# Gate and up projections of the second batch as seven block products with stored weight sums

## The chip, the cores and the metric

The kernel runs on one core of a Trainium2 chip. The metric is the device time of one execution in microseconds (us), as the median of several runs. Engines: TensorE (PE) multiplies into PSUM banks, VectorE (DVE) and ScalarE (ACT) read those banks and work element by element, GpSimd (POOL) works on SBUF only, SyncE (SP) issues the transfers. Each engine follows its own instruction list in order, and semaphores hold it back until the work that it needs is there.

## What is computed

One layer: attention with linear state, then a gated feed-forward with 2:4 sparsity. The change is in the feed-forward of the second of two batches; the reference for it, cut to what matters:

```python
h = jax.nn.silu(jnp.einsum('bsh,hi->bsi', x, w_gate)) * jnp.einsum('bsh,hi->bsi', x, w_up)
h_sparse = _sparsify_2to4(h)      # of each 4 neighbours keep the 2 of largest magnitude
return jnp.einsum('bsi,ih->bsh', h_sparse, w_down)
```

Here b is 2, s is 1024, h is 512 and i is 2048, all in float32.

## The kernel before

Every product of two float32 matrices is done in three passes on TensorE: each operand is split into a rounded part ("hi", made by an ACT cast) and the rest ("lo", made by a subtraction on POOL or DVE), and `three` issues hi·hi, lo·hi and hi·lo, each a 128x128 by 128x512 matmul.

The feed-forward runs in 64 beats, `slot_f(n)`, n from 0 to 63; 0 to 31 belong to the first batch, 32 to 63 to the second. A unit is 8 beats: 512 of the 2048 hidden features, held as four rows of 128, for two halves of 512 tokens. One beat makes one row for one half: `gate(n)` (four contraction blocks times three passes, 12 matmuls, into a bank of `psG`), one down product `down(y)` (12 matmuls, `psO` or `psD`, the two halves of `bank_od`), and the up projection (12 matmuls, a bank of `psU`). `down_at(n)` puts down product y at beat y+6 for n below 60; one stands at beat 61, and nine follow from beat 64.

Behind TensorE, per beat: ACT takes silu of the gate bank, DVE multiplies it with the up bank into `hidden`, ACT takes the magnitude (`ab`). After every fourth beat DVE ranks the four rows (`pair`, three passes each, then `keep_two`: ten masks and four products with a mask), ACT casts the four masked rows, POOL makes the lows of rows 0 and 1, and DVE those of rows 2 and 3 (for the last group, `d == STEPS - 1`, DVE all four). The down products of that group wait for these (`low_landed`). DVE also adds each finished down bank to `Y`.

Weights come through `stage` in the order of `PLAN`: SP loads, ACT casts, POOL subtracts, three beats or more ahead of their use. The order on each engine is the written order of its own `slot_f`; nothing is scheduled by a tool. The core of the beat on TensorE:

```python
if n > 0:
    gate(n)
if y is not None:
    down(y)
split_wait(g, ("u", u, j))
g.wait_ge(dve_h, n - 1)
project(psU[n % 2], 4 + j, half).then_inc(pe_u, 1)
```

## Time and profile before

| | |
|---|---|
| median of 3 runs | 1196.28 us (1195.75 to 1196.78) |
| span of the profiled execution, first to last instruction | 1194.3 us |
| between that span and the median | 1.98 us |
| TensorE busy | 1183.0 us, 99% of the span |
| DVE, ACT, POOL busy | 762.5, 497.5, 493.6 us |
| mean DMA | 80 GB/s |

The profile gives the span of its execution and no other time for it; the median of the runs lies 1.98 us above. Matmuls are pipelined: a row shows one as 0.39 us long, but the next starts 0.23 us after it, and the distance of starts is what one costs. An engine's busy time says little alone; what counts is which engine another one waits for.

### The profile page before, as it was taken

Reading aid. Unit: us, or ns where it says so; the run is one execution under the profiler, and the core shown is the slowest. Engines: PE = TensorE matmul, PEld = TensorE weight load, DVE = VectorE, ACT = ScalarE, POOL = GpSimd, SP = SyncE. Lnnn points to the kernel's source line nnn. Section 1 sums busy time; section 2 is a strip of 40 time slices with the busy share of each in tenths; the row PEclk is TensorE's granted clock in tenths of the full one; section 3 lists DMA queues with packets and bytes.
Section 4 is the critical chain, followed back from the end, with each engine's and each line's share of the span. In section 5 each row is a group of like instructions: output and inputs, shape, how many; then the busy total and the mean of one; then the engine's idle time right before and its main releaser. Section 6 shows DMA issues by size and latency. Waiting matters only on the chain.

```text
span 1194.3 us, 16009 instructions
## 1 busy us (share of the span) xinstructions
PE 1183.0 (99%) x5958; PEld 998.5 (84%) x5958; DVE 762.5 (64%) x1300; ACT 497.5 (42%) x981; POOL 493.6 (41%) x399
## 2 busy tenths in 40 slices
PE   9999999999999999999999999999999999999997
PEld 7888888888888888888888888888888888888885
DVE  8944756756664456666665476676567765555568
ACT  5534444544544345455355443433333342333322
POOL 6421533515555125244245444443425552334313
PEclk9999999999999999999999999999999999999998
DMA  7221323323534214133143222211103231212111
GB/s 225 80 78 52 102 72 80 89 49 80 146 98 141 58 47 131 47 87 94 30 124 102 97 80 71 71 62 45 62 12 105 97 98 45 62 44 62 45 44 71
DMA packets 58222, 95.03 MB, mean 80 GB/s; under 512 B 6944, under 2 KB 15392, under 8 KB 58144
## 3 DMA queue, kind: packets, MB, share of 16 engines
q1 hardware_dynamic: 58144, 94.01, 27.2%
q8 instruction: 47, 0.77, 0.3%
q14 instruction: 31, 0.25, 0.1%
HBM read 67.24 MB, written 11.53 MB: 66 GB/s over the span
## 4 chain that ended last, share of the span: by engine, by line
PE 95%; DVE 3%; DMA 0%; issue 0%; POOL 0%; ACT 0%; SPq 0%; DVEq 0%
PE bank_q L567 10%; PE bank_q L565 10%; PE bank_q L566 10%; PE bank_y L567 5%; PE bank_y L566 5%; PE bank_y L565 5%; PE bank_od L724 5%; PE bank_od L565 4%; PE bank_od L566 4%; PE bank_od L567 4%; PE bank_od L727 4%; PE bank_t L567 4%; PE bank_t L565 4%; PE bank_t L566 4%; PE bank_s L565 4%; PE bank_s L566 4%
## 5 line engine op out<-in xcount | busy, mean ns | idle before, releaser
L565 PE MATMUL bank_q<-x_hi,w_hi 128*128 128x512 f32 x432 | 172.9, 400 | 0.0
L1339 POOL TENSOR_TENSOR w_lo<-stage,w_hi 128x512 fp32r<-128x512 f32 x80 | 109.3, 1376 | 147.9 <-ACT w_hi L891 147.2
L567 PE MATMUL bank_q<-x_lo,w_hi 128*128 128x512 f32 x432 | 168.9, 391 | 0.0
L566 PE MATMUL bank_q<-x_hi,w_lo 128*128 128x512 f32 x432 | 168.3, 390 | 0.0
L1339 POOL TENSOR_TENSOR big_lo<-hidden,big_hi 128x512 fp32r<-128x512 f32 x30 | 69.0, 2321 | 188.5 <-ACT big_hi L1006 188.5
L1339 POOL TENSOR_TENSOR big_lo<-q_rows,big_hi 128x1024 fp32r<-128x1024 f32 x31 | 74.0, 2386 | 117.2 <-ACT big_hi L930 117.2
L997 ACT ACTIVATE scratch<-hidden 128x512 f32<-128x512 f32 x64 | 40.6, 634 | 176.2 <-DVE hidden L1255 176.2
L567 PE MATMUL bank_y<-wout_lo,a_hi 128*128 128x512 f32 x256 | 100.0, 391 | 0.0
L565 PE MATMUL bank_y<-wout_hi,a_hi 128*128 128x512 f32 x256 | 99.8, 390 | 0.0
L566 PE MATMUL bank_y<-wout_hi,a_lo 128*128 128x512 f32 x256 | 99.8, 390 | 0.0
L567 PEld LDWEIGHTS bank_q<-x_lo,w_hi 128*128 128x128 f32 x432 | 81.1, 188 | 17.6
L724 PE MATMUL bank_od<-v_rows,scratch 128*128 128x130 f32 x512 | 95.2, 275 | 0.0
L566 PEld LDWEIGHTS bank_q<-x_hi,w_lo 128*128 128x128 f32 x432 | 81.3, 188 | 15.4
L565 PEld LDWEIGHTS bank_q<-x_hi,w_hi 128*128 128x128 f32 x432 | 81.2, 188 | 15.3
L959 ACT ACTIVATE scratch<-bank_od,small 128x128 f32<-128x128 f32 x256 | 73.5, 374 | 42.1 <-DVE small L1161 42.1
L727 PE MATMUL bank_od<-st_rows,q_rows 128*128 128x130 f32 x448 | 86.6, 275 | 0.0
L1339 POOL TENSOR_TENSOR wout_lo<-stage,wout_hi 128x512 fp32r<-128x512 f32 x44 | 67.2, 1552 | 42.3 <-ACT wout_hi L891 42.3
L971 ACT CAST a_hi<-bank_s 128x512 fp32r<-128x512 f32 x64 | 37.6, 587 | 111.6 <-PE bank_s L689 111.6
L724 PEld LDWEIGHTS bank_od<-v_rows,scratch 128*128 128x128 f32 x512 | 79.1, 191 | 3.7
L1344 POOL TENSOR_TENSOR small<-small 128x1 f32<-128x1 f32 x64 | 38.0, 593 | 86.4 <-DVE small L1072 85.8
L1271 DVE TENSOR_TENSOR y_acc<-bank_od,y_acc 128x512 f32<-128x512 f32 x42 | 28.8, 685 | 63.7 <-PE bank_od L567 63.7
L727 PEld LDWEIGHTS bank_od<-st_rows,q_rows 128*128 128x128 f32 x448 | 67.5, 190 | 0.0
(333 smaller groups left out, 2987.3 us busy)
## 6 DMA issues: line engine op xcount, KB each, us to landing
q_rows<-scratch SPq DMA_DIRECT2D x116, 128.0 KB, 2.3
x_rows<-x SPq DMA_DIRECT2D x48, 256.0 KB, 2.9
stage<-wq SPq DMA_DIRECT2D x32, 256.0 KB, 2.7
stage<-wo SPq DMA_DIRECT2D x32, 256.0 KB, 2.7
stage<-wg SPq DMA_DIRECT2D x32, 256.0 KB, 2.6
stage<-wu SPq DMA_DIRECT2D x32, 256.0 KB, 2.8
stage<-wd SPq DMA_DIRECT2D x32, 256.0 KB, 2.6
x<-x_rows SPq DMA_DIRECT2D x16, 256.0 KB, 2.4
```

The lines of the kernel that those rows point to most:

```text
L565: pe.matmul(ps, whi, xhi, start=first, stop=False, skip_group_check=True)
L566: pe.matmul(ps, wlo, xhi, start=False, stop=False, skip_group_check=True)
L567: return pe.matmul(ps, whi, xlo, start=False, stop=last, skip_group_check=True)
L724: ins = pe.matmul(o, Sf[:, h * P:(h + 1) * P], Vr[:, c, :], start=True, stop=first, skip_group_check=True)
L727: ins = pe.matmul(o, Q[:, (2 * p + h // 2) % 4, h % 2, t], St[:, :], start=False, stop=True, skip_group_check=True)
L959: act.activation(Tn[:, h * P:(h + 1) * P], sums[:, h // 2, h % 2, 0:P], ACT.Identity, scale=share[:, h:h + 1]).then_inc(act_a, 1)
L971: copy(Ah[:, :, :].rearrange("p h t -> p (h t)"), psS[:, :]).then_inc(act_ah, 1)
L997: act.activation(ab[:, i, :], hid[:, i, :], ACT.Abs).then_inc(act_ab, 1)
L1271: dve.tensor_tensor(Y[:, t, :], down_bank(y), Y[:, t, :], ALU.add).then_inc(dve_yf, 1)
L1339: return pool.tensor_tensor(dst, full, hi.bitcast(F32), ALU.subtract)
L1344: pool.tensor_tensor(rstd[q % 4], mv[q % 4][:, 1:2], mhalf, ALU.pow).then_inc(pool_rs, 1)
```

## The change

For beats 32 to 63 the two token halves are taken together with pairs of weight rows and pairs of contraction halves, as 2x2 block matrices, and multiplied with seven block products in place of eight (the Winograd form of Strassen's scheme). Four beats form a quad k (0 to 7): two weight rows of a unit for both halves, gate and up. One block product is two contraction blocks times three passes: 6 matmuls. The PE functions `products_12`, `products_67`, `products_5` and `products_34` are the four beats of a quad; gX, gY, uX, uY are four banks. Products that several results need stay in a bank: ACT copies the bank (`keep_sums`) while TensorE goes on accumulating into it, and DVE adds the other bank to the copy (`gate_sum`, `up_sum`). A beat's down product stands between its gate and its up products; `down_beat` gives its beat: for y of 32 to 51 later than before, and 52 to 55 all at beat 64, four downs in a row ahead of the eight of beats 65 to 72.

The sums of weight blocks are made in beats 0 to 20 of the first batch (`sum_weights` on DVE, four passes of 128x256 in each of 16 rounds, a cast on ACT, a subtraction on POOL), stored to device memory (`s_keep`), and loaded back split, straight into a ring of five weight buffers (`load_unit`). The sums of token blocks (`combine_x`, ten passes of 128x1024) are made in beats 28 to 31. Of the seven weight units of a quad, numbers 0, 1 and 6 are unsummed: these are loaded whole, cast by ACT (`split_unit`) and subtracted by POOL, and TensorE waits for them in `unit_wait`. The turning of the second batch's rows moves from beats 8 to 22 to beats 13 to 26. The last group of hidden rows has no special path any more: POOL makes its lows of rows 0 and 1.

```diff
+def down_beat(y):
+    if y < EDGE:
+        return y + 6
+    if y >= LAST:
+        return y + 9
+    return SLOTS if y > 51 else 8 * (y // 8) + 11 + min(y % 8, 6)
+
+
+def add_beat(y):
+    n = down_beat(y)
+    return n if n >= SLOTS or n < EDGE else n + 1
...
+def quad_of(n):
+    return (n - EDGE) // 4, n % 4
+
+
+def unit_free(v):
+    k, j = v // 7, v % 7
+    return ("g", "u", "g", "u", "g", "u", "u")[j], 6 * k + (2, 2, 4, 4, 5, 5, 6)[j]
...
-MID_1 = [8, 10, 12, 14, 16, 18, 20, 22]
+MID_1 = [13, 15, 17, 19, 22, 24, 25, 26]
...
+            def load_unit(v):
+                k, j = v // 7, v % 7
+                i = v % RING
+                if v < RING:
+                    g.wait_ge(pe_u if v == 4 else pe_g, EDGE - 3 + v % 4)
+                else:
+                    side, count = unit_free(v - RING)
+                    g.wait_ge(pe_ux if side == "u" else pe_gx, count)
+                if j < 2:
+                    for half in HALVES:
+                        sp.dma_start(ring_lo[:, i, half], (wu if j else wg)[k // 2, 2 * (k % 2)][:, half]
+                                     ).then_inc(ld_r[i], 16)
+                elif j < 6:
+                    sums_kept(g, 2)
+                    sums_kept(g, 3)
+                    sp.dma_start(w_hi[:, i, :].bitcast(F32), s_keep[2 * k + j % 2, 0, j // 4]).then_inc(ld_r[i], 16)
+                    sp.dma_start(w_lo[:, i, :].bitcast(F32), s_keep[2 * k + j % 2, 1, j // 4]).then_inc(ld_r[i], 16)
+                else:
+                    for up in range(2):
+                        sp.dma_start(ring_lo[:, i, HALVES[up]], (wu if up else wg)[k // 2, 2 * (k % 2) + 1][:, HALVES[1]]
+                                     ).then_inc(ld_r[i], 16)
...
+            def product(ps, v, side, of, first):
+                wh, wl = w_hi[:, v % RING, HALVES[side]], w_lo[:, v % RING, HALVES[side]]
+                for kk in range(2):
+                    c = slice(kk * P, kk * P + P)
+                    ins = three(ps, wh[:, c], wl[:, c], of[0][:, kk, :], of[1][:, kk, :], first and kk == 0, kk == 1)
+                return ins
+
...
+            def products_12(k, downs):
+                v = 7 * k
+                unit_wait(v)
+                g.wait_ge(dve_xl, len(TURNS))
+                if k:
+                    g.wait_ge(act_s, 4 * k - 1)
+                else:
+                    g.wait_ge(act_sg, EDGE - 1)
+                product(gX, v, 0, B11, True).then_inc(pe_gx, 1)
+                if k:
+                    g.wait_ge(dve_cg, 3 * k)
+                else:
+                    g.wait_ge(dve_h, EDGE)
+                product(gY, v, 1, B21, True).then_inc(pe_gx, 1)
+                for y in downs:
+                    down(y)
+                unit_wait(v + 1)
+                if k:
+                    g.wait_ge(dve_hx, 4 * k - 1)
+                product(uX, v + 1, 0, B11, True).then_inc(pe_ux, 1)
+                if k:
+                    g.wait_ge(dve_cu, 3 * k)
+                product(uY, v + 1, 1, B21, True).then_inc(pe_ux, 1)
+
...
+            def products_5(k, downs):
+                v = 7 * k
+                unit_wait(v + 4)
+                g.wait_ge(act_n, 6 * k + 3)
+                product(gX, v + 4, 1, T1, False).then_inc(pe_gx, 1)
+                for y in downs:
+                    down(y)
+                unit_wait(v + 5)
+                g.wait_ge(act_n, 6 * k + 4)
+                product(uX, v + 5, 1, T1, False).then_inc(pe_ux, 1)
+
+            def products_34(k, downs):
+                v = 7 * k
+                g.wait_ge(act_n, 6 * k + 5)
+                product(gX, v + 4, 0, B22, False).then_inc(pe_gx, 1)
+                g.wait_ge(dve_cg, 3 * k + 2)
+                g.wait_ge(pool_t, 4)
+                unit_wait(v + 6)
+                product(gY, v + 6, 0, T4, False).then_inc(pe_gx, 1)
+                for y in downs:
+                    down(y)
+                g.wait_ge(act_n, 6 * k + 6)
+                product(uX, v + 5, 0, B22, False).then_inc(pe_ux, 1)
+                g.wait_ge(dve_cu, 3 * k + 2)
+                product(uY, v + 6, 1, T4, False).then_inc(pe_ux, 1)
 
             def slot_a(s):
...
+                elif n < SLOTS:
+                    k, beat = quad_of(n)
+                    (products_12, products_67, products_5, products_34)[beat](k, downs_at(n))
...
+            def keep_sums(k, i):
+                u, h = NU + k // 2, i // 2
+                row = 2 * (k % 2) + (i > 0)
+                g.wait_ge(pe_gx, 6 * k + (1, 3, 4)[i])
+                g.wait_ge(dve_hx, 4 * k - (1, 0, 2)[i])
+                g.wait_ge(pe_at, SLOTS)
+                g.wait_ge(pe_pv, SLOTS)
+                copy(gates[(0, 2, 1)[i]], gX).then_inc(act_n, 1)
+                hid1_free(g, u, row, h)
+                g.wait_ge(pe_ux, 6 * k + (1, 3, 4)[i])
+                copy(hid1(u, row, h), uX).then_inc(act_n, 1)
...
+            def split_hidden(d):
+                for i in range(4):
+                    g.wait_ge(dve_hs, 4 * d + i + 1)
+                    g.wait_ge(pe_d, 4 * (d - 1))
+                    copy(hidden(d)[0][:, i, :], hid1(d // 2, i, d % 2)).then_inc(act_hh, 1)
...
+                if EDGE <= n < SLOTS:
+                    k, beat = quad_of(n)
+                    v, late = k // 2, k % 2
+                    if beat == 0:
+                        if not late and v:
+                            absolute(v - 1, 1, 0)
+                        if k:
+                            keep_sums(k, 0)
+                        silu(k, 0)
+                        if late:
+                            absolute(v, 0, 1)
+                    if beat == 1:
+                        keep_sums(k, 1)
+                        if v:
+                            split_hidden(2 * (NU + v - 1) + late)
+                        if n == EDGE + 1:
+                            cast_t(3)
+                    if beat == 2:
+                        keep_sums(k, 2)
+                        silu(k, 1)
+                        split_unit(7 * k + 6)
+                        if late:
+                            absolute(v, 0, 0)
+                        elif v:
+                            absolute(v - 1, 1, 1)
+                    if beat == 3:
+                        silu(k, 2)
+                        silu(k, 3)
+                        if k + 1 < QUADS:
+                            split_unit(7 * k + 7)
+                            split_unit(7 * k + 8)
+                if n == SLOTS:
+                    absolute(NU - 1, 1, 0)
...
+            def sum_weights(r):
+                two, three = [sum_raw(r)[:, 0, half] for half in HALVES]
+                four, one = [sum_raw(r)[:, 1, half] for half in HALVES]
+                g.wait_ge(ld_s[sum_buffer(r)], 32 * (sum_uses(r) + 1))
+                dve.tensor_tensor(one, three, one, ALU.add).then_inc(dve_s1, 1)
+                dve.tensor_tensor(three, two, three, ALU.subtract)
+                g.wait_ge(dve_s1, 2 * r + 1)
+                dve.tensor_tensor(two, one, two, ALU.subtract).then_inc(dve_s1, 1)
+                g.wait_ge(dve_s1, 2 * r + 2)
+                dve.tensor_tensor(four, four, two, ALU.subtract).then_inc(dve_ss, 1)
...
+            def keep_masks(v, h):
+                own = 8 * (2 * v + h)
+                g.wait_ge(dve_pr, pair_number(v, 1, h) + 1)
...
+            def gate_sum(k, i):
+                to = gates[i]
+                g.wait_ge(act_n, 6 * k + (1, 5, 3)[i])
+                g.wait_ge(pe_gx, 6 * k + (2, 4, 6)[i])
+                dve.tensor_tensor(to, to, gY, ALU.add).then_inc(dve_cg, 1)
...
+                    if beat == 1:
+                        gated(k, 0)
+                        for y in downs:
+                            add_down(y)
+                        if v:
+                            keep_rows(v - 1, late)
+                            hidden_lows(v - 1, late)
+                        if late:
+                            pair_1(v, 0, 1)
+                    if beat == 2:
+                        gate_sum(k, 1)
+                        for y in downs:
+                            add_down(y)
+                        up_sum(k, 1)
+                        if late:
+                            pair_1(v, 0, 0)
+                    if beat == 3:
+                        gated(k, 1)
+                        for y in downs:
+                            add_down(y)
+                        if v and not late:
+                            pair_1(v - 1, 1, 1)
+                        gate_sum(k, 2)
+                        gated(k, 2)
+                        up_sum(k, 2)
+                if n == SLOTS:
+                    pair_1(NU - 1, 1, 0)
+                    add_down(downs[0])
+                    keep_masks(NU - 1, 0)
+                    add_down(downs[1])
+                    keep_rows(NU - 1, 0)
+                    hidden_lows(NU - 1, 0)
+                    for y in downs[2:]:
+                        add_down(y)
+                if n == SLOTS + 1:
+                    pair_1(NU - 1, 1, 1)
+                    keep_masks(NU - 1, 1)
```

ACT, second batch before: the list of one stretch of beats 56 and 57 (`w_hi`, `u_hi`: gate and up weights of the last unit; `d_hi`: a down weight; `ab` and the silu results lie in `scratch`).

```order
L1006 CAST big_hi<-hidden 128x512 [waits dve_hs] x4
L891 CAST w_hi<-stage 128x512 [waits ld_w2]
L891 CAST u_hi<-stage 128x512 [waits pe_u,ld_w3]
L891 CAST d_hi<-stage 128x512 [waits ld_w0]
L997 ACTIVATE scratch<-hidden 128x512 [waits dve_rank,dve_h]
L1001 ACTIVATE scratch<-bank_s 128x512 [waits pe_g]
```

ACT, the change, beats 49 to 51 (second to fourth of quad 4): L1321 and L1324 are the copies of gX and uX in `keep_sums`, L1339 the casts of the masked rows, L1312 and L1309 silu, L1299 `split_unit`.

```order
L1321 COPY scratch<-bank_q 128x512 [waits pe_gx]
L1324 COPY hid_g<-bank_q 128x512 [waits pe_ux,pool_hl]
L1339 CAST big_hi<-hidden 128x512 [waits pe_d,dve_hs]
L1339 CAST big_hi<-hidden 128x512 [waits dve_hs]
L1339 CAST big_hi<-stage 128x512 [waits dve_hs] x2
L1321 COPY scratch<-bank_q 128x512 [waits pe_gx]
L1324 COPY hid_g<-bank_q 128x512 [waits pe_ux,pool_hl]
L1312 ACTIVATE scratch<-scratch 128x512 [waits dve_cg]
L1299 CAST w_hi<-w_lo_ld 128x512 [waits ld_r4]
```

The casts of the masked rows now stand behind a copy of an up bank (a wait for `pe_ux`), and the cast of weight unit 6 behind a second such copy and behind a silu that waits for DVE's `gate_sum` (`dve_cg`).

DVE behind beat 63, before: the last four mask and row steps of the last group, its four lows, and the first two adds of down products.

```order
L1231 TENSOR_TENSOR scratch<-scratch 128x512 [waits dve_self]
L1233 TENSOR_TENSOR hidden<-hidden,scratch 128x512 [waits dve_self]
L1234 TENSOR_TENSOR hidden<-hidden,scratch 128x512
L1236 TENSOR_TENSOR hidden<-hidden,scratch 128x512 [waits dve_self]
L1239 TENSOR_TENSOR x_lo<-hidden,x_hi 128x512 [waits act_hh] x4
L1271 TENSOR_TENSOR y_acc<-bank_od,y_acc 128x512 [waits pe_d]
L1271 TENSOR_TENSOR y_acc<-bank_y,y_acc 128x512 [waits pe_d]
```

DVE behind beat 63, the change: the end of the last group but one (masked rows L1711, lows L1717), two adds, and the start of the last group (`pair_1`, L1685 to L1687, and `keep_masks` from L1692).

```order
L1751 TENSOR_TENSOR y_acc<-bank_od,y_acc 128x512 [waits pe_d]
L1711 TENSOR_TENSOR hidden<-hidden,scratch 128x512 [waits dve_kt]
L1711 TENSOR_TENSOR hidden<-hidden,scratch 128x512
L1711 TENSOR_TENSOR stage<-stage,keep_92 128x512
L1711 TENSOR_TENSOR stage<-stage,scratch 128x512
L1717 TENSOR_TENSOR big_lo<-stage,big_hi 128x512 [waits act_hh] x2
L1751 TENSOR_TENSOR y_acc<-bank_od,y_acc 128x512 [waits pe_d] x2
L1685 TENSOR_TENSOR scratch<-scratch 128x512 [waits act_aa]
L1686 TENSOR_TENSOR scratch<-scratch 128x512
L1687 TENSOR_TENSOR scratch<-scratch 128x512
L1692 TENSOR_TENSOR scratch<-scratch 128x512 [waits dve_pr]
```

Two groups of hidden rows are ranked behind the last up product where one was before.

## Rows read from the trace of the kernel before

**Rows 1.** Page: busy us (share, instructions) by engine; shares of the ending chain.
```profile
PE 1183.0 (99%) x5958; PEld 998.5 (84%) x5958; DVE 762.5 (64%) x1300; ACT 497.5 (42%) x981; POOL 493.6 (41%) x399
...
PE 95%; DVE 3%; DMA 0%; issue 0%; POOL 0%; ACT 0%; SPq 0%; DVEq 0%
```

**Rows 2.** Windows: two units of the first batch, one of the second; columns first.
```profile
core 0: us, PE busy (x) PEld busy (x) DVE busy (x) ACT busy (x) POOL busy (x), PEclk, DMA share, GB/s
...
663.00:728.00 65.00, 65.00 (x290) 53.84 (x289) 42.01 (x70) 27.21 (x47) 33.50 (x29) 1.00 0.28 89
728.00:793.00 65.00, 65.00 (x296) 53.65 (x295) 45.45 (x77) 23.50 (x42) 27.38 (x23) 1.00 0.19 59
...
988.00:1053.00 65.00, 65.00 (x288) 53.69 (x287) 37.52 (x62) 20.23 (x37) 23.68 (x16) 1.00 0.17 49
```

**Rows 3.** Timeline of PE (start us, us, instruction): beat 58's gate begins; its down begins.
```profile
1120.23 0.39 PE L565 MATMUL bank_q<-x_hi,w_hi 128*128 128x512 f32 x1
...
1122.95 0.39 PE L565 MATMUL bank_od<-wout_hi,big_hi 128*128 128x512 f32 x1
```

**Rows 4.** Timeline behind that gate: ACT reads its bank; a weight's cast and its low.
```profile
1123.15 0.60 ACT L1001 ACTIVATE scratch<-bank_q 128x512 f32<-128x512 f32 x1 [1.36 <-PE bank_q L567]
...
1123.65 0.61 ACT L891 CAST d_hi<-stage 128x512 fp32r<-128x512 f32 x1
...
1124.34 1.29 POOL L1339 TENSOR_TENSOR d_lo<-stage,d_hi 128x512 fp32r<-128x512 f32 x1 [2.15 <-ACT d_hi L891]
```

**Rows 5.** Timeline of ACT: three instructions back to back.
```profile
1150.54 0.64 ACT L997 ACTIVATE scratch<-hidden 128x512 f32<-128x512 f32 x1 [3.38 <-DVE hidden L1255]
1151.08 0.58 ACT L1001 ACTIVATE scratch<-bank_s 128x512 f32<-128x512 f32 x1
1151.56 0.61 ACT L891 CAST x_hi<-stage 128x512 fp32r<-128x512 f32 x1
```

**Rows 6.** Timelines of PE, DVE and ACT behind the last up product (first down at 1161.03).
```profile
1161.03 0.39 PE L565 MATMUL bank_od<-wout_hi,big_hi 128*128 128x512 f32 x1
...
1161.23 0.69 DVE L1255 TENSOR_TENSOR hidden<-bank_t,scratch 128x512 f32<-128x512 f32 x1 [2.95 <-PE bank_t L567]
1162.62 0.69 DVE L1208 TENSOR_TENSOR scratch<-scratch 128x512 bf16<-128x512 f32 x1 [0.70 <-ACT scratch L997]
...
1164.55 0.69 DVE L1215 TENSOR_TENSOR scratch<-scratch 128x512 bf16<-128x512 f32 x1
...
1167.83 0.69 DVE L1227 TENSOR_TENSOR hidden<-hidden,scratch 128x512 f32<-128x512 f32 x1
...
1169.10 0.68 DVE L1233 TENSOR_TENSOR hidden<-hidden,scratch 128x512 f32<-128x512 f32 x1
...
1161.96 0.63 ACT L997 ACTIVATE scratch<-hidden 128x512 f32<-128x512 f32 x1 [2.85 <-DVE hidden L1255]
```

**Rows 7.** Timelines of DVE, ACT and POOL: a group's first masked row, casts and lows.
```profile
1143.34 0.68 DVE L1227 TENSOR_TENSOR hidden<-hidden,scratch 128x512 f32<-128x512 f32 x1
...
1146.59 3.32 DVE L1239 TENSOR_TENSOR big_lo<-hidden,big_hi 128x512 fp32r<-128x512 f32 x2
...
1144.06 0.62 ACT L1006 CAST big_hi<-hidden 128x512 fp32r<-128x512 f32 x1 [3.99 <-DVE hidden L1227]
1145.33 1.82 ACT L1006 CAST big_hi<-hidden 128x512 fp32r<-128x512 f32 x3 [0.65 <-DVE hidden L1233]
...
1144.76 4.60 POOL L1339 TENSOR_TENSOR big_lo<-hidden,big_hi 128x512 fp32r<-128x512 f32 x2 [19.13 <-ACT big_hi L1006]
```

**Rows 8.** Groups by line and form (xcount | busy, mean ns | idle): last lows; normalising.
```profile
L936 ACT ACTIVATE y_acc<-y_acc,small 128x512 f32<-128x512 f32 x35 | 28.4, 816 | 21.4 <-POOL small L1357 21.1
...
L1239 DVE TENSOR_TENSOR x_lo<-hidden,x_hi 128x512 fp32r<-128x512 f32 x4 | 2.5, 684 | 0.0
```

**Rows 9.** TensorE's last matmul, and a window of 1 us behind it (PEclk after counts).
```profile
1185.61 0.39 PE L567 MATMUL bank_od<-x_lo,x_hi 128*128 128x512 f32 x1
...
1188.00:1189.00 1.00, 0.00 (x0) 0.00 (x0) 1.00 (x3) 0.69 (x1) 0.78 (x1) 0.62 0.00 0
```

490 lines of the change are left out of this document (425 added, 65 removed).

## The prediction

> **What bounds the kernel now.** I read the page first: TensorE is busy for 99% of the span and holds 95% of the chain that ended last [rows 1]. The windows say the same of every stretch of the feed-forward: PE is busy for all of it at the full clock, DVE for 37.5 to 45.5 us of 65 [rows 2]. So only two things move the time: fewer matmuls, and new waits of TensorE. A matmul costs the distance of starts: the 12 of a gate take 1122.95 - 1120.23 = 2.72 us [rows 3], so 0.2267 us each, 1.36 for a block product of 6, 2.72 for a down, 8.16 for a beat of 36. The other engines matter by their latencies behind TensorE, which the timelines give. ACT starts 0.20 after the slot of the last matmul has ended (1123.15 against 1122.95) and works 0.60 [rows 3, 4]. Instructions of ACT in a row start 0.54 and 0.48 apart [rows 5]. A weight's low on POOL starts 0.69 after its cast and takes 1.29 [rows 4]. DVE to ACT takes 0.73 from start to start, ACT to DVE 0.66; three ranking passes take 1.93 (0.64 each); the ten masks with one masked row take 1169.10 - 1164.55 = 4.55, so about 3.9 without it [rows 6].
>
> **What is removed.** A quad had 96 gate and up matmuls and has 84; eight quads lose 96, and 96 x 0.2267 = **21.8 us** leave TensorE's path. With no wait the time would be 1196.3 - 21.8 = 1174.5. The down products are as many as before.
>
> **What is added in the first batch.** Of the new DVE passes, 64 are half as wide as a row that takes 0.68 and ten twice as wide: at most 64 x 0.68 + 10 x 1.36 = 57 us, in 32 beats of 8.16 = 261 us in which DVE works about 42 to 45 of each 65 [rows 2], 175 in all. 232 of 261 fits. POOL's 16 double-width lows are 16 x 2.6 = 41 us on top of 33.5 per 65, 134 in all, and fit too. TensorE there waits for silu and for products of one beat earlier, so I put this at 0 (up to 4 if a queue runs late). The transfers (mean DMA share 0.28 or less in these windows) come beats ahead of their use: 0. The moved turning of the rows costs nothing by itself.
>
> **Wait one: the seventh weight unit.** In the fourth beat of every quad gX is followed by gY, which needs POOL's low of weight unit 6. Its cast stands on ACT behind the copy of uX of the third beat and behind a silu. From the end of that uX: 0.20 to the copy, 0.54 to the silu, 0.48 to the cast, 0.69 to POOL, 1.29 there: 3.2, with hand-over 3.3. TensorE has only gX in between, 1.36. So it waits at least **1.9 us, eight times**: 15.5. Nothing hides it: the down product of the third beat lies ahead of uX, and that of the fourth behind gY.
>
> **Wait two: the sum that the silu needs.** In quads 2 to 7 `gate_sum` of the third beat stands on DVE behind the masked rows' lows, these behind the casts, and the casts on ACT behind the copy of uX of the second beat. From the end of that uX: copy at 0.20; casts from 0.74, 0.61 apart (three in 1.82 [rows 7]), so the third ends at 2.6; two lows on DVE beside POOL's two, 3.3 [rows 7], to 5.9; in odd quads one ranking, 1.9, to 7.8. Then 0.73 to the silu, 0.48, 0.69, 1.29: gY can start at 9.1 (even) or 11.0 (odd). TensorE fills 4 x 1.36 = 5.4, and 2.7 more where the third beat has a down (quads 3, 5, 7; 4 and 6 have none): it waits 3.7 (even) or 2.9 (odd). Lows without the company on POOL take 0.68 each [rows 8] and would leave the 1.9 of wait one. The row with both engines at it is the nearer one; I take 3.5 and 2.7.
>
> **Wait three: where the cover is thin.** Quad 0: `keep_two` of the first batch now stands behind `up_sum`, at the end of beat 32. From there 0.2 + 0.7, masks 3.3 to the first masked row, 3.8 to the end of the last cast (1143.34 to 1147.15 [rows 7]): 8.0; silu 0.5, a normalising step 0.8 [rows 8], copy of gX 0.6: 9.9 against a beat of 8.16, a wait of 1.7, and then the 1.9. Quad 1: 1.9. Between quads 1 and 2 no down lies behind gY: `gate_sum` 0.2, 0.73 to silu, 0.5, 0.69, 1.29 = 3.4 against 2.7, and SP issues that weight's load behind a store of `x_rows` that waits for POOL: 0.7 to 2.3, I take 1.5. Quad 2 has no down in three beats: from the end of the first beat `up_sum` 0.9, masks 3.9, one product 0.6, then 6.6 to the last low (1143.34 to 1149.91 [rows 7]): 12.0, and 3.2 to gY: 15.2, against 5.4 + 2.7 + 1.4 = 9.5; I take 5.
> Quads together: 3.6 + 1.9 + 1.5 + 5 + 3 x 2.7 + 2 x 3.5 = **27 us** (16 with every wait at its floor, 32 if queues run late).
>
> **Wait four: behind beat 63.** Before, one group was left, DVE made its four lows alone, and five downs covered it. Now two groups are left. Group 14, from the end of the last uY: `up_sum` and product 1.6 to the first magnitude, 0.54 to the second, 0.66 to the ranking, 1.93, an add 0.64, masks 3.9, an add 0.64: first masked row at 9.9; its lows on POOL and DVE end 6.0 to 6.6 later [rows 7], at about 16. Four downs cover 10.9, and the fifth goes through with the lows and ends near 17.7 instead of 13.6: 4 us. Group 15, on DVE behind it: two adds 1.3, ranking 1.9, masks 3.9, an add and a statistics pass 1.3, lows 6: 30.4. Its first down ends at about 32; three downs after 17.7 and itself would give 28.6: 3.4 us. Together **7.5 us** (4 with lows as in [rows 8], 10). The adds and stores behind the last down stay.
>
> **Sum.** The profiled span 1194.3 - 21.8 + 27 + 7.5 = 1207.0, and the 2.0 between this span and the median: **1209**. By the bounds: 20 to 42 us of waits, 1194.5 to 1216.5.
>
> **A page against this change.** TensorE's last matmul ends at 1186.0, and the granted clock is 0.62 on average between 1188 and 1189 [rows 9]: idle, the engine had gone from its 2.4 GHz level towards 1.2. The kernel before has no gap inside, so its rows do not show what waits of 2 to 5 us between dense stretches do to the clock. The Trainium skill ("TensorE: Matmul & The Clock Gate", section "A second HAM failure mode: psum-queue depth-cycling") says of a kernel that cycles through PSUM banks that short idles between groups of matmuls make the clock go down and up, and that each burst pays for it. No run here shows a matmul at the low clock. By that page the sum would be that of rival B, by the rows without it 1209.
>
> **Rivals.**
> A, the forecast: the waits as summed, at the full clock. 1209.
> B, the clock falls in the waits. There are eight waits of 2.7 us or more. If it falls in half of them, and 12 matmuls behind each run at half the clock (4 x 2.72 = 11 us more): 1220. For it: [rows 9]; against it: dense matmuls stand on both sides of every wait, at 1.00 in [rows 2].
> C, every wait sinks to its floor, because DVE's and POOL's lows do not meet: 20 us of waits against 21.8. About 1195.
> D, faster: POOL's low of unit 6 is ready in time, so that waits one and two vanish. Left are the tail's 7.5 and the 7 that quads 0, 1 and 2 keep for other reasons: 1189. It decides from 1.8 us per quad: below (21.8 - 7.5) / 8 the change gains, whatever else. For it: the load is early, and the cast itself needs nothing of uX. Against it: ACT takes its list in order, and every row puts a price on that list.
> That the change does not remove its matmuls can be left out: the order counts 96 fewer.
>
> **How the numbers follow.** A 0.62, B 0.17, C 0.12, D 0.09. A measurement of this kernel can tell about 0.2% (2.4 us) from no change. A and B are slower (0.79; a little of A's low end is not). C lies on both sides: 0.02 slower, 0.07 same, 0.03 faster; D is faster. So 0.12 faster, 0.08 same, 0.80 slower. The range leaves out D, the lower half of C and the far end of B: 1197 to 1222.
>
> **What would show it.** In the profile after: PE busy for less than all of the second batch's windows; gY's first matmul of every fourth beat released by POOL's low of `w_lo`, with about 1.9 us of idle in quads 0 and 1 and 2.7 to 5 in the later ones; the first windows without any idle of PE; about 4 and 3.4 us before the lows of groups 14 and 15 at the end. Wrong would be: waits for unit 6 under 1.8 us (D), a clock under 1.00 in the second batch (B), or idle of PE in beats 0 to 31.

## The result and the profile after

The changed kernel takes 1260.6 us (median of 4 runs, 1257.4 to 1261.7) against 1196.3 before on the same chip: a ratio of 1.0535 (95% interval 1.0520 to 1.0549), 64 us slower. The prediction was 1209. The profiled execution spans 1259.2 us. The runs below stand on several chips, and the kernel before takes 1196.0 to 1196.4 us on each of them, so times can be compared as they are.

From the page after: busy time by engine, and the chain that ended last. They answer [rows 1].

```profile
PE 1189.3 (94%) x5862; PEld 991.6 (79%) x5862; DVE 883.2 (70%) x1416; ACT 532.4 (42%) x1041; POOL 541.9 (43%) x417
...
PE 18%; DVE 10%; issue 2%; ACT 2%; POOL 1%; DMA 0%; SPq 0%; DVEq 0%; ACTq 0%
```

The 96 matmuls are gone (5958 to 5862), and TensorE is still busy 6 us longer than before. DVE has 121 us more to do. The chain no longer stays on TensorE. It is followed back only to 817 us, so the shares add up to a third of the span, and of that third TensorE has little more than half.

The windows after. The first four lie in the first batch and answer [rows 2], the last two in the quads. Columns as there: length, busy us of PE, PEld, DVE, ACT and POOL, granted clock, DMA share, GB/s.

```profile
core 0: us, PE busy (x) PEld busy (x) DVE busy (x) ACT busy (x) POOL busy (x), PEclk, DMA share, GB/s
...
663.00:728.00 65.00, 61.44 (x269) 49.97 (x268) 62.75 (x84) 25.59 (x42) 41.55 (x26) 1.00 0.59 202
728.00:793.00 65.00, 61.24 (x272) 49.75 (x271) 56.50 (x77) 26.24 (x44) 42.68 (x27) 1.00 0.50 168
793.00:858.00 65.00, 55.06 (x224) 44.16 (x224) 53.84 (x83) 23.78 (x40) 35.33 (x23) 0.89 0.46 155
858.00:923.00 65.00, 65.00 (x294) 53.74 (x293) 47.75 (x75) 21.41 (x37) 20.57 (x15) 1.00 0.19 59
923.00:1055.00 132.00, 111.07 (x440) 87.71 (x439) 92.20 (x139) 51.03 (x87) 66.26 (x50) 0.91 0.37 123
1055.00:1187.00 132.00, 119.79 (x507) 96.56 (x506) 86.63 (x138) 47.18 (x87) 35.01 (x25) 0.97 0.33 102
```

Three things were forecast otherwise. TensorE idles in the first batch (61 and 55 of 65, where [rows 2] has 65). DVE is nearly full there (62.75 where it had 42.01). And the granted clock is under 1.00 in three of the six windows.

What TensorE waited for, whole program (us in total, times, longest):

```profile
PE bank_t L774 <- POOL w_lo L1915: 19.6, 8, 2.8
PE bank_od L774 <- DVE wout_lo L1500: 7.1, 3, 5.0
PE bank_y L827 <- ACT x_rows L1235: 6.6, 2, 4.1
PE bank_t L774 <- DVE hidden L1768: 5.8, 1, 5.8
PE bank_od L774 <- DVE y_acc L1751: 4.8, 4, 1.6
PE bank_q L774 <- ACT scratch L1321: 4.0, 2, 2.5
PE bank_q L774 <- POOL w_lo L1915: 3.8, 1, 3.8
```

The first line is the wait at gY of the fourth beat, eight times, as forecast. The second and third lie in the first batch, with four more waits of 0.7 to 1.1 us from other groups; the fourth is the passage into the second batch.

**Where the time went.** Beat 32's first matmul (the 4735th in both traces) is a landmark. Timeline of PE before, then after:

```profile
907.51 0.39 PE L565 MATMUL bank_q<-x_hi,w_hi 128*128 128x512 f32 x1
```
```profile
932.51 0.40 PE L774 MATMUL bank_q<-x_hi,w_hi 128*128 128x512 f32 x1
```

It starts 25.0 us later with the same matmuls ahead of it; 0.4 of that was there before the first batch's feed-forward began. So beats 0 to 31 lose 24.6 us: 17.3 in nine waits seen on the timeline, about 5 in matmuls at a lower clock, and 1.5 at the ends of the waits. (An idle counts from the end of a matmul's row, 0.39 us behind its start, where the next could have started after 0.23; so each wait costs about 0.16 more than its idle.) From there to the end of the span it took 286.8 us before; without 21.8 it would be 265.0, and it is 326.7: 61.7 lost. The timeline has 41.2 of that as waits: 5.8 at the passage, 30.2 in the quads, 5.2 behind beat 63. Of the remaining 20 us, 3.6 are the ends of these 19 waits, and 17 are matmuls that start more than 0.3 us apart, at the lower clock.

### The profile page after: what moved, and what is told of

Its sections match the earlier page's. It is cut to its first block and busy times, and to the rows that moved or that the text cites. A ratio compares the mean times of both kernels' runs of the same rounds, so it can differ in the third digit from the quotient of the medians.

```text
span 1259.2 us, 16248 instructions
## 1 busy us (share of the span) xinstructions
PE 1189.3 (94%) x5862; PEld 991.6 (79%) x5862; DVE 883.2 (70%) x1416; ACT 532.4 (42%) x1041; POOL 541.9 (43%) x417
## 5 line engine op out<-in xcount | busy, mean ns | idle before, releaser
L774 PE MATMUL bank_q<-x_hi,w_hi 128*128 128x512 f32 x464 | 188.8, 407 | 7.7 <-ACT scratch L1321 4.0
L776 PE MATMUL bank_q<-x_lo,w_hi 128*128 128x512 f32 x464 | 183.2, 395 | 0.0
L775 PE MATMUL bank_q<-x_hi,w_lo 128*128 128x512 f32 x464 | 182.8, 394 | 0.0
L1915 POOL TENSOR_TENSOR w_lo<-stage,w_hi 128x512 fp32r<-128x512 f32 x60 | 81.4, 1366 | 114.5 <-ACT w_hi L1190 113.6
L774 PEld LDWEIGHTS bank_q<-x_hi,w_hi 128*128 128x128 f32 x464 | 88.6, 191 | 26.7 <-POOL w_lo L1915 4.6
L1915 POOL TENSOR_TENSOR big_lo<-hidden,big_hi 128x512 fp32r<-128x512 f32 x24 | 49.2, 2071 | 128.1 <-ACT big_hi L1364 79.6
L775 PEld LDWEIGHTS bank_q<-x_hi,w_lo 128*128 128x128 f32 x464 | 88.7, 191 | 16.7
L774 PE MATMUL bank_t<-x_hi,w_hi 128*128 128x512 f32 x112 | 47.1, 421 | 25.3 <-POOL w_lo L1915 19.6
L774 PE MATMUL bank_od<-wout_hi,big_hi 128*128 128x512 f32 x144 | 58.5, 407 | 13.0 <-DVE wout_lo L1500 7.1
L1352 ACT ACTIVATE scratch<-hidden 128x512 f32<-128x512 f32 x32 | 20.3, 634 | 110.6 <-DVE hidden L1768 110.5
```

Of the source, the lines that this page charges most:

```text
L774: pe.matmul(ps, whi, xhi, start=first, stop=False, skip_group_check=True)
L775: pe.matmul(ps, wlo, xhi, start=False, stop=False, skip_group_check=True)
L776: return pe.matmul(ps, whi, xlo, start=False, stop=last, skip_group_check=True)
L1352: act.activation(ab[:, i, :], hid[:, i, :], ACT.Abs).then_inc(act_ab, 1)
L1915: return pool.tensor_tensor(dst, full, hi.bitcast(F32), ALU.subtract)
```

## What makes the first batch late

DVE's passes of the sums are longer than any row let me expect. Timelines of DVE, then of POOL (start us, us, instruction):

```profile
673.98 1.50 DVE L1657 TENSOR_TENSOR x_part<-x_part 128x256 f32<-128x256 f32 x1
675.52 2.50 DVE L1659 TENSOR_TENSOR x_part<-x_part 128x256 f32<-128x256 f32 x1
...
683.73 0.41 DVE L1657 TENSOR_TENSOR x_part<-x_part 128x256 f32<-128x256 f32 x1
```
```profile
673.74 1.46 POOL L1915 TENSOR_TENSOR wout_lo<-stage,wout_hi 128x512 fp32r<-128x512 f32 x1
675.16 2.58 POOL L1915 TENSOR_TENSOR x_lo<-x_part,x_hi 128x1024 fp32r<-128x1024 f32 x1
```

Alone a pass takes 0.41. Beside POOL it ends 0.3 us after POOL's instruction does (675.48 against 675.20, 678.02 against 677.74), whatever its own length. The Trainium skill ("SBUF — State Buffer", section "Who interferes with whom") has the rule: a DVE instruction with two SBUF inputs contends with a GpSimd instruction that reads SBUF, and of two that contend, the one that comes second is blocked for the whole instruction of the first. The trace agrees.

**Experiment e1: the passes left out.**

```diff
-                dve.tensor_tensor(one, three, one, ALU.add).then_inc(dve_s1, 1)
-                dve.tensor_tensor(three, two, three, ALU.subtract)
...
-                dve.tensor_tensor(four, four, two, ALU.subtract).then_inc(dve_ss, 1)
+                dve.tensor_tensor(four[:, 0:1], four[:, 0:1], two[:, 0:1], ALU.subtract).then_inc(dve_ss, 1)
```

> Left out: the four passes of DVE that make a weight sum (a one-column pass stays in their place, behind the same load); ACT's casts, POOL's double-width lows, all loads and stores stay. The stored weights are then no sums, so the second batch computes something else with the same work. Theory S, DVE is late in the first batch because of these passes (56.6 us in the trace of the changed kernel, where 64 passes of 0.42 would be 27): TensorE's 17 us of waits in beats 0 to 31 fall below 4 and the low clock behind them goes too, about 7 us: 1236 to 1242. Theory T, the waits come from the loads of these weights (DVE stood 5.5 and 3.3 us for them) and from the work of ACT and POOL that stays: at least two thirds of the waits remain, 1252 or more.

Measured: 1232.9 us (ratio to before 1.0308, 1.0293 to 1.0324), 27.7 less. Its windows in the first batch:

```profile
728.00:793.00 65.00, 65.00 (x294) 53.68 (x293) 47.25 (x79) 27.81 (x45) 41.69 (x28) 1.00 0.58 194
793.00:858.00 65.00, 65.00 (x294) 53.65 (x292) 47.79 (x79) 27.01 (x46) 36.72 (x26) 1.00 0.45 150
```

TensorE is full again at the full clock, with the transfers (share 0.58 and 0.45), casts and lows all in place, and the granted clock of the second of these windows goes from 0.89 to 1.00 with the waits. Theory S holds, T falls: the first batch is late through DVE's passes. Beat 32 starts 24.0 us earlier. Some 4 us more are won behind it, where the waits are the same (41.4 us against 41.2) but fewer matmuls ran at the low clock; S had not forecast these.

**Experiment e2: the sums' lows on DVE.** POOL's subtraction is taken out and DVE gets it, one beat behind the sum:

```diff
+                    if SUM_AT[r] + 1 == n:
+                        g.wait_ge(act_ss, r + 1)
+                        dve.tensor_tensor(sum_split(r)[1], sum_raw(r), sum_split(r)[0].bitcast(F32),
+                                          ALU.subtract).then_inc(pool_ss, 1)
```

> The 16 lows of the weight sums (128x1024) go from POOL to DVE, one beat behind the sums as before. Theory L, a pass of DVE with two SBUF inputs does not end before an instruction that POOL has under way: the 64 passes fall from 56.6 us together to about 30, the other passes of DVE get shorter too, 16 lows of 1.22 add 19.5; DVE has about 10 us or more less to do, waits in beats 0 to 31 fall from 17 to 10 or less, time 1243 to 1254. Theory W, DVE simply has too much work and its passes are as long as they are: 20 us more on DVE, waits grow by 5 to 20 us, time 1262 to 1285.

Measured: 1248.2 us (1.0436, 1.0420 to 1.0451), 12.4 less. DVE has 16 instructions more and is busy for 871 us instead of 883. One of the four passes, by line and form (xcount | busy us, mean ns | idle before), after and in e2:

```profile
L1657 DVE TENSOR_TENSOR x_part<-x_part 128x256 f32<-128x256 f32 x16 | 13.2, 826 | 0.0
```
```profile
L1657 DVE TENSOR_TENSOR x_part<-x_part 128x256 f32<-128x256 f32 x16 | 8.8, 552 | 0.0
```

The four together fall from 56.6 to 37.9 us. Theory L holds; POOL's other lows keep them above the 27 that 64 lone passes would take. A wait of 5.5 us stays in this run; some 20 us ahead of it DVE stands 2.4 us for a load and has no idle from there to the multiply that TensorE's chain needs.

**Experiment e6: the loads a beat ahead.**

```diff
-SUM_AT = [0, 1, 2, 3, 5, 6, 7, 9, 10, 11, 13, 14, 16, 17, 19, 20]
+SUM_AT = [0, 1, 2, 3, 4, 5, 6, 7, 8, 9, 12, 13, 16, 17, 20, 21]
```

> The 16 sums are made in beats 0 to 9, 12, 13, 16, 17, 20 and 21, so that every load is issued a beat ahead of its sum (before: loads of sums 10 to 15 are issued in the sum's own beat), and the last four turned rows go to beats 24 to 27. Theory A, DVE's stands of 5.5 and 3.3 us for such loads are what makes beats 12 to 22 late: the waits between 760 and 855 us (12.9 us) fall below 4 and the low clock there (about 6 us) goes: 1243 to 1250. Theory B, the prolonged passes alone are enough to make DVE late, and six sums in six beats press harder: waits move ahead to beats 4 to 10 and the time stays within 1255 to 1268.

Measured: 1251.5 us (1.0471, 1.0441 to 1.0502), 9.1 less. Both theories are half right. The 12.9 us of waits between 760 and 855 are gone to the last one, and 7.5 us stand between 700 and 743 where 2.6 stood, since ten sums now follow each other there.

## The passage into the second batch

DVE at the end of beat 31, TensorE's wait, and the matmuls behind it (timelines after):

```profile
935.04 1.92 DVE L1680 TENSOR_TENSOR stage<-x_hi,stage 128x1024 f32<-128x1024 f32 x1
936.99 2.17 DVE L1680 TENSOR_TENSOR stage<-stage,x_lo 128x1024 f32<-128x1024 f32 x1
939.08 0.68 DVE L1768 TENSOR_TENSOR hidden<-bank_t,scratch 128x512 f32<-128x512 f32 x1
```
```profile
939.82 0.79 PE L774 MATMUL bank_t<-x_hi,w_hi 128*128 128x512 f32 x1 [5.76 <-DVE hidden L1768]
...
942.54 0.63 PE L774 MATMUL bank_od<-d_hi,big_hi 128*128 128x512 f32 x1
942.97 0.63 PE L775 MATMUL bank_od<-d_hi,big_lo 128*128 128x512 f32 x1
```

The gating multiply that frees the bank stands behind two passes of `combine_x`. Behind the wait matmuls start 0.43 apart, half of the rate of [rows 3], and the granted clock is half too, the lower of its two levels (1.2 and 2.4 GHz):

```profile
940.00:945.00 5.00, 5.00 (x12) 3.94 (x13) 2.58 (x4) 1.84 (x3) 4.48 (x4) 0.50 0.46 157
```

**Experiments e5 and e9: these two passes two beats later**, their cast on ACT and low on POOL one beat later.

```diff
-                for step in {28: (0, 1), 29: (2, 3, 4), 30: (5, 6, 7), 31: (8, 9)}.get(n, ()):
+                for step in {28: (0, 1), 29: (2, 3, 4), 30: (5, 6, 7), 33: (8, 9)}.get(n, ()):
```

> The last two of the ten 128x1024 passes that combine the rows go from the end of beat 31 to the end of beat 33 on DVE, their cast and low one beat later on ACT and POOL. Theory A, the 5.8 us that TensorE stands before the second product of beat 32 are DVE's: the gating multiply stands behind these two passes, which take 4.0 us from start to start there. The wait falls to about 1.7, the 1.45 and 1.63 behind it shrink, and the clock of 0.74 in the ten microseconds behind it rises: 1250 to 1256. Theory B, the passes only hold up something else in beats 33 to 35 (a sum, or the rows' low that the fourth beat needs): 1258 to 1265.

Measured: 1268.9 us (1.0603, 1.0564 to 1.0643), slower than either theory. The timeline of PE tells why:

```profile
936.22 0.50 PE L774 MATMUL bank_t<-x_hi,w_hi 128*128 128x512 f32 x1 [1.76 <-DVE hidden L1768]
...
958.85 0.79 PE L774 MATMUL bank_q<-x_hi,w_hi 128*128 128x512 f32 x1 [15.50 <-POOL x_lo L1915]
```

The wait did fall from 5.76 to 1.76. But POOL's low of the third rows' sum counted nine of the ten passes, and one of them was now behind it. e9 mends the count (`(T2, raw_t2, 9)` to `8`):

> As with the last two row passes in beat 33, but POOL's low of the third rows' sum (T2) counts eight of the ten passes instead of nine, so that it doesn't stand behind the moved ones: in the run before, TensorE stood 15.5 us for it. Theory A, this count alone made that run slow, and the passage into the second batch is DVE's list: the 15.5 go, the first wait stays near 1.8 instead of 5.8: 1249 to 1256. Theory B, the passage needs these passes early in any case (T4's low for beat 35): 1258 or more.

Measured: 1254.5 us (1.0487, 1.0470 to 1.0504), 6.1 less than the changed kernel, the wait at 1.77. Theory A holds: 4 us of wait, and about 2 of clock, which is granted in full (1.00) between 937 and 944 now.

## The quads: list order, the clock, and the place of the downs

The wait at gY in quad 1, on ACT, POOL and PE (timelines after). It answers [rows 4]:

```profile
996.55 0.59 ACT L1324 COPY stage<-bank_q 128x512 f32<-128x512 f32 x1 [0.77 <-PE bank_q L776]
997.03 0.64 ACT L1312 ACTIVATE scratch<-scratch 128x512 f32<-128x512 f32 x1
997.57 0.61 ACT L1299 CAST w_hi<-w_lo_ld 128x512 fp32r<-128x512 f32 x1
```
```profile
998.26 1.27 POOL L1915 TENSOR_TENSOR w_lo<-w_lo_ld,w_hi 128x512 fp32r<-128x512 f32 x1 [1.19 <-ACT w_hi L1299]
```
```profile
999.67 0.47 PE L774 MATMUL bank_t<-x_hi,w_hi 128*128 128x512 f32 x1 [1.80 <-POOL w_lo L1915]
```

Copy, silu, cast, low, matmul: the chain of the prediction, step by step, and 1.80 where it said 1.9.

**Experiment e3: unit 6 cast first.**

```diff
+                        split_unit(7 * k + 6)
                         keep_sums(k, 2)
                         silu(k, 1)
-                        split_unit(7 * k + 6)
```

> In the third beat of a quad ACT casts the seventh weight unit ahead of the copies of gX and uX and of the silu, instead of behind them. Theory A, as in the prediction (wait one and two: the unit's low stands behind the copy of uX and a silu): the 1.80 of quads 0 and 1 vanish; in quads 2 to 7 gY then waits only for the sum, which is ready 0.7 + 0.5 + 0.7 + 1.3 = 3.2 us before the unit was, so the 2.2 to 2.8 vanish too; 19.6 us of waits fall below 4, and some low clock with them: 1234 to 1244. Theory B, the cast now stands in front of the copies and holds them, so that the sums and silus are as late as the unit was: waits come back at the next products, 1252 or more.

Measured: 1250.4 us (1.0449, 1.0431 to 1.0466), 10.2 less, between the theories. Its waits:

```profile
PE bank_q L774 <- POOL w_lo L1915: 8.7, 4, 4.7
...
PE bank_t L774 <- DVE hidden L1768: 5.8, 1, 5.8
PE bank_q L774 <- ACT scratch L1321: 5.8, 3, 3.0
PE bank_t L774 <- DVE scratch L1724: 3.9, 3, 1.3
...
PE bank_t L774 <- POOL w_lo L1915: 1.6, 3, 0.6
```

At gY 19.6 us became 5.5 (the last two lines), so the chain was the cause. But 4.9 came back at the next quad's first product (first line, 3.8 before), whose unit stands behind the next two silus, and 1.8 and 2.0 at a copy and behind an addition.

**Experiment e7: the next lists too.** On top of e3, in the fourth beat:

```diff
-                        silu(k, 2)
-                        silu(k, 3)
                         if k + 1 < QUADS:
                             split_unit(7 * k + 7)
+                        silu(k, 2)
+                        if k + 1 < QUADS:
                             split_unit(7 * k + 8)
+                        silu(k, 3)
```

and on DVE `hidden_lows` and one `pair_1` behind `gate_sum`.

> On top of unit 6 cast first: the next quad's first two units are cast ahead of the last two silus instead of behind them, and on DVE the masked rows' lows and one ranking stand behind the sum of the third beat instead of ahead of it. Theory A, what was left with unit 6 first (8.7 us for the low of a first unit, 3.9 us for that sum, 5.8 us for copies) is the same kind of thing, a list order, and falls below 8 us: 1234 to 1244. Theory B, the lists are full and every step that goes ahead holds another: 1248 to 1256 as with unit 6 first alone.

Measured: 1247.6 us (1.0430, 1.0414 to 1.0445), 2.8 below e3, so nearer to B. Most of the small waits went; the one between quads 1 and 2 grew from 4.7 to 6.0, and the one behind beat 63, 3.5 in e3, to 4.4.

**Experiment e4: the wait filled with matmuls.**

```diff
                 g.wait_ge(pool_t, 4)
+                product(gY, v + 5, 0, T4, False)
                 unit_wait(v + 6)
```

> TensorE gets six more matmuls (a block product with the weights of unit 5, 1.36 us at the full clock) in the fourth beat of each quad, between the wait for the sum and the wait for the seventh unit, where it stood idle for 1.8 to 2.8 us; the value of gY is then another one, all other engines keep their lists. Theory C, idle of this size lowers TensorE's clock and the matmuls behind pay for it: the extra work lies in the idle time, the granted clock between 1000 and 1220 us rises towards 1.00, and the time falls by 5 to 10 us, to 1250 to 1256. Theory D, the clock answers only the longer waits before quad 0 and between quads 1 and 2: no change, 1259 to 1262. Theory E, the waits are not idle for a fixed release but follow TensorE: eight times 1.36 more, 1268 to 1273.

Measured: 1252.6 us (1.0474, 1.0454 to 1.0494): 48 matmuls more, and 8 us less. Quads 3 to 7, from the first product of quad 3 to the first down of beat 64, three windows: in after, in e1, whose quads are those of after, and in e4:

```profile
1041.37:1213.03 171.66, 156.63 (x661) 126.55 (x660) 117.13 (x182) 62.23 (x115) 46.25 (x33) 0.97 0.30 93
```
```profile
1013.20:1184.79 171.59, 156.57 (x661) 126.76 (x660) 116.86 (x182) 62.13 (x115) 45.80 (x33) 0.97 0.30 93
```
```profile
1039.09:1206.12 167.03, 160.62 (x692) 128.50 (x691) 117.65 (x182) 61.35 (x113) 47.70 (x35) 1.00 0.30 96
```

With 30 matmuls (6.8 us) more these quads take 4.6 us less. The waits fall by 8.7, and 3.3 less is lost to matmuls that start more than 0.3 us apart: the clock is 1.00 where it was 0.97. e2, e5, e6 and e9, which leave these quads as they are, have 0.97 there as well. So for quads 3 to 7 theory C holds. The Trainium skill ("TensorE: Matmul & The Clock Gate", section "A second HAM failure mode: psum-queue depth-cycling"), which the prediction weighed, says that short idles between groups of matmuls are paid for in the clock. The trace agrees: 0.97 with idles of 2.6 to 2.8 us, 1.00 with these filled.

The rest of the 8 us is not shown to come from the filling. From beat 32 to the end of quad 2 slow matmuls cost 9.6 us in after, 7.0 in e4 and only 4.9 in e1 and e2, where the waits are those of after (21 us). The profiled execution of e4 is the slowest of its four (1256.2 us).

**Experiment e12: the downs behind the ups.** One half of the change undone, in each of the four product functions as here:

```diff
-                for y in downs:
-                    down(y)
                 unit_wait(v + 5)
                 g.wait_ge(act_n, 6 * k + 4)
                 product(uX, v + 5, 1, T1, False).then_inc(pe_ux, 1)
+                for y in downs:
+                    down(y)
```

> The changed kernel with one part undone: in the second batch a beat's down products stand behind its up products again instead of between its gate and its up products; the seven block products, the kept sums and all lists of the other engines stay. Theory A, the place of the downs takes cover away from gY of the fourth beat: behind uX of the second and third beats 2.72 us more of TensorE's work would lie before it where those beats have a down, so the waits there (19.6 us) fall to 5 to 12 and some clock comes back: 1240 to 1252. Theory B, the downs between gate and up cover as much for the up products (their sums and multiplies on DVE), and as much waiting comes back there: 1256 to 1266.

Measured: 1243.0 us (1.0396, 1.0378 to 1.0413), 17.6 less. Of the eight waits four are left:

```profile
PE bank_t L774 <- POOL w_lo L1915: 8.7, 4, 3.3
```

Theory A holds. A down between uX and the next gX covers the chain behind uX; between gX or gY and uX it covers nothing that was late. This half of the change alone costs 17.6 us.

## How separate the causes are

**Experiments e8, e10 and e11** put the moves together with the downs where the change has them.

> All of it together: the lows of the sums on DVE, the sums in the earlier beats, the last two row passes in beat 33, unit 6 first and the lists of the quads reordered. If the causes are separate, the first batch gives back 20 to 25 us, the passage into the second 5 to 8, the quads 15 to 25 with the clock: 1203 to 1220. If they share one slack (DVE late in one place makes up for another), less: 1221 to 1240. The kernel before has 1196.

> All moves again, with that count mended, ACT's cast of a sum at the beginning of its beat (so that DVE's low at the end of it doesn't wait for it), the sums in beats 0 to 4, 6 to 10, 13, 14, 17, 18, 21 and 22, in the second batch a beat's weight loads ahead of its row stores on SP, and the first addition behind beat 63 ahead of a ranking. Theory A, each wait of the first combined run has its own cause: 15.5 and the clock behind it (3), 9.2 in the first batch and the clock (2), 5.6 between quads 1 and 2 and 4.4 in the tail go for the most part, 1240 - 33 = 1207, 1202 to 1214. Theory B, they return in other places: 1215 to 1230. The kernel before has 1196.

> The same, and the fourth beat's down product stands between gX and gY instead of between gY and uX, so that in the six quads that have one there 2.72 us of work cover what is left of gY's waits. Theory A, cover at that place is worth what is still waited for there (0.6 to 1.8 in four quads) and some clock: 3 to 8 us below the run without it. Theory B, the down itself waits there (its sums' addition, its lows) or gY's bank is late for the next sum: same or slower by up to 5 us.

Measured: e8 1240.3 us (1.0372, 1.0355 to 1.0389), with the wait of 15.5 us of e5 in it; e10 1220.9 (1.0205, 1.0190 to 1.0220); e11 1220.4 (1.0203, 1.0186 to 1.0220). e8 ends at the upper edge of its second range, e10 inside its second. In e11 gY's waits shrink, and two of 1.4 us come up where the moved down waits for an addition: no gain.

**Experiments e13 and e14** take the downs behind the ups as well, and POOL's row statistics behind its weight lows.

> All moves of the second combined run but DVE's reordered list and the moved addition, with the downs behind the ups as in the last run, and with POOL's row statistics of the second batch behind its weight lows (between quads 1 and 2 the low of unit 14 stood behind one of them for 4.6 us). Theory A, the causes are separate and the 21.8 us of removed products show once they are gone: 1174.5, plus about 3 of waits in the first batch, 5 at the passage, 7 in the quads, 7 behind beat 63 and 6 of clock: 1198 to 1208. Theory B, the quads' lists are bound by something that returns under any order (DVE's passes, 100 us of 132 in the last run): 1212 to 1225. The kernel before has 1196.

> The same with DVE's reordered list (masked rows' lows and one ranking behind the sum of the third beat) and the first addition behind beat 63 ahead of a ranking. Theory A, with the downs' cover in place the sum is early enough already and the reordering only moves rankings later, into the tail (4.3 us there in the runs that had it): 2 to 6 us slower than without it. Theory B, the sum is still what gY waits for: 2 to 6 us faster.

Measured: e13 1206.2 us (1.0083, 1.0067 to 1.0099), the best of all; e14 1207.5 (1.0096, 1.0079 to 1.0113), which the intervals don't tell from e13, so neither theory of e14 holds. e13's longest waits:

```profile
PE bank_q L780 <- ACT scratch L1327: 7.9, 2, 4.1
PE bank_od L780 <- DVE y_acc L1758: 4.0, 2, 2.4
PE bank_q L780 <- DVE hidden L1775: 3.6, 2, 2.2
PE bank_t L780 <- POOL big_lo L1927: 2.5, 1, 2.5
```

No wait at gY is left. 54.4 of the 64.3 us came back with the same matmuls, by the order of the work, by earlier loads and by 16 lows that moved to DVE. Five of these moves were run alone (e2, e3, e6, e9, e12) and gave 55.4 us between them. So most of the causes look separate, though e3 and e12 both shorten the waits at gY.

**Experiments e15 and e16** went for the rest: the rows' statistics a beat later, the even quads' masked casts behind the copies, and, in e16, the sums spread again.

> On top of e13: the first batch's final row statistics, normalising and additions run a beat later (in quad 0 ACT's copy of gX stood behind a normalising step that waited for POOL, 4.1 us of TensorE's time), and in even quads the masked rows' casts and lows stand behind the third beat's copies and sum (3.8 us in quad 2). Theory A, these two waits and the low clock behind them (together about 4 us) go: 1206.2 - 12 = 1194, 1192 to 1199, level with the kernel before or a little faster. Theory B, the casts' lows are then late for the down product of the fourth beat, or the additions late for their banks: 1200 to 1208.

> The same with the sums in beats 0 to 3, 5 to 7, 9 to 11, 14, 15, 18, 19, 22 and 23 (the changed kernel's own beats where their loads were in time, a beat or more later where they weren't), so that no sum stands in the beat ahead of keep_two's own (beats 4 and 8), where 2.2 and 1.4 us of waits were left. Theory A: those 3.6 us go, 2 to 5 us below e15. Theory B: the last rows turned in beats 25 to 27 wait for the stores of the last sums, same or slower by up to 4.

Measured: e15 1214.3 us (1.0151, 1.0136 to 1.0166), e16 1211.2 (1.0132, 1.0115 to 1.0149). Theory B of e15 is nearer, though the time lies above its range: quad 0's 4.1 fell to 1.8, but the sum that gY needs is late again, for quad 2's fourth beat (2.3) and, as the last sum of quads 2, 4 and 6, for the first beat of the next quad (1.8, 1.1 and 1.1),

```profile
PE bank_t L780 <- DVE scratch L1733: 6.2, 4, 2.3
```

and the passage's wait rose from 1.6 to 3.8. e16 lies 3.1 us below e15, with overlapping intervals: of the two waits that it was to remove 0.5 each is left, another rose from 0.6 to 1.9, and most of the difference lies behind beat 31, where its waits are no shorter (24.2 us against 22.3) but less was lost to the clock. So the last ten microseconds are not separate, as far as these two runs show: DVE and ACT have room by their totals, and a step moved ahead of one wait stands in front of another. No version here beats the kernel before; whether one exists stays open.

## Why the prediction was wrong

**What bounds the kernel, and what is removed**: right. 96 matmuls are gone, and with most waits taken away (e13) 1206 is reached although DVE is busy for 126 us more than before. From beat 32 on e13 takes 290.8 us: the 265.0 of the account above, 17.7 of waits, 7.2 of slow matmuls and 1.3 at the waits' ends.

**The first batch, priced at 0 (up to 4): the step that failed first.** It measured 24.6. It set 232 us of DVE against 261 and called that room. Two things are wrong in it. The passes were priced from rows with nobody beside them. They cost 56.6 for the sums and 13.5 for the ten of 128x1024, which is 70 where 57 was the most, and the rankings beside POOL's new lows grew too (the first pass of the first batch's 15 rankings, L1616, from a mean of 844 ns to 1242). The row was at hand: two lows of DVE beside POOL's take 3.3 in [rows 7] and 0.68 each in [rows 8]. I used it in the quads and not here. And a total below the span says nothing of lateness: the queue stood behind a load (5.5 and 3.3 us) and behind the passes just when TensorE needed a weight's low (L1500) or a turned row. e1 shows the passes to be the cause, e2 the length beside POOL, e6 the loads. "The transfers come beats ahead" failed with it: loads of sums 10 to 15 are issued in the beat that uses them.

**The passage, priced within that 0**: 5.8, by two of the ten passes (e9). The ten were in the sum as DVE's time, and not as something that the gating multiply stands behind.

**Wait one and two**: right in place, chain and size. Quads 0 and 1 1.9 forecast and 1.80 measured; quads 3, 5 and 7 2.7, measured 2.8; quads 4 and 6 3.5, measured 2.64 (in quad 4 the two lows of DVE took 2.55, not 3.3). e3 and e12 show chain and cover to be as described.

**Wait three**: the sum of the quads, 27 forecast (16 to 32), measured 30.2. In its parts: between quads 1 and 2 1.5 forecast and 3.75 measured (the low stood behind ACT's cast, a silu and DVE's sum, and this sum behind a ranking and a statistics pass; in e10, with the cast ahead of the silu, POOL's own statistics step stood in front of the low, and in e13, with that moved, 1.0 is left); quad 2 5, measured 2.51 + 2.24; quad 0 1.7, measured 1.45 + 1.63. Two downs that waited 0.6 and 0.7 for an addition were in no term.

**Wait four**: 7.5 forecast, 5.2 measured.

**The clock: rival B's mechanism, added to everything.** It had a chance of 0.17 and 11 us, "dense matmuls stand on both sides of every wait" against it. About 22 us were lost to matmuls at the low clock (5 and 17); e1 shows this loss go with the first batch's waits, e4 with those of quads 3 to 7. How much is lost in quads 0 to 2 differs between kernels with the same waits, and no run shows why. The rivals were written as if one of them would be true; A's waits and B's clock were both. And more waits than the eight fed it, since the first batch and the passage had their own.

**Rivals C and D** fell: no wait of quads 2 to 7 went to its floor by itself, and the low of unit 6 was late in every quad. What would have shown the forecast wrong, idle in beats 0 to 31 and a clock under 1.00, is what the windows show.

In numbers: 1207.0 forecast for the span, +24.6 first batch, +5.8 passage, +3.2 quads, -2.3 tail, +17 clock behind beat 31, +3.6 at the waits' ends there: 1259, against 1259.2.

## What to carry to other kernels

When work is added to an engine "with room", price each instruction by the row in which its neighbour engine works too, and ask which instruction of the old list stands behind it and who waits for that; a total below the span is no answer. Where TensorE must wait for a chain on three other engines, put its independent work (here the downs) directly behind the product that starts the chain: that order was worth 17.6 us with nothing else changed. And add waits and clock, rather than choose between them: in quads 3 to 7 of e4 a TensorE kept busy with useless matmuls ended 4.6 us sooner than an idle one.

## What the runs showed of the hardware

- A DVE subtraction with both inputs in SBUF takes 0.41 us alone (128x256) and up to 2.6 beside a POOL subtraction: it ends with POOL's instruction, not after its own length. A DVE instruction that reads one operand from PSUM is not touched (L1768: 0.68 to 0.69 in all five places where it lies inside a POOL pass).
- After an idle of 5.76 us matmuls started 0.43 apart, from 940.41 to about 945, where 0.2267 is the pitch; after idles of 2.6 to 2.8 us the clock fell in some places (0.83 between 1100 and 1110) and stayed at 1.00 in others (behind 1137). What tells these apart stays open. In quads 0 to 2 kernels with the same 21 us of waits lost 4.9 (e1, e2) and 9.6 us (after) to slow matmuls.
- Six additional matmuls in each idle of 2.6 to 2.8 us of quads 3 to 7 brought the granted clock there from 0.97 to 1.00, and these quads took 4.6 us less. The whole program, with eight such groups, was 8 us shorter.
